# Closer attention slots, the next group's first norm one pass earlier, and 17 weight chunks split in their ring places

## The chip, the cores and the metric

One core of a Trainium2 chip runs the whole program. The metric is the device time in microseconds (us), the median of some runs; the profile is of one further execution. Its engines are PE (TensorE, with PEld for its weight loads), DVE (VectorE), ACT (ScalarE), POOL (GpSimd) and SP (SyncE, which only issues DMAs here).

## The reference

The input x is 32 sequences of 64 tokens, 256 wide, float32. A layer of cross-attention and a layer of experts follow one another, each with a residual.

```python
# attention: 16 heads of 16; context of 64 tokens, the last 16 are the DCA part
q = ln_head(layernorm(x) @ Wq + bq); k = ln_head(y_main @ Wk + bk); v = y_main @ Wv + bv
kd, vd = the same from y[-16:] with Wkv_dca
ctx = softmax(q k^T / 4) v + softmax(q kd^T / 4) vd
x = x + ctx @ Wo + bo
# experts: 32, of 96 inner columns, the 8 best by softmax, those under 0.05 dropped
h = layernorm(x); c = routing_weights(h @ gate.T)          # tokens x 32
for e in range(32):
    g, u = split(h @ w_gu[e].T); out += (silu(g) * u) @ w_d[e].T * c[:, e]
x = x + out
```

## The kernel before

Every float32 product is made of three products of rounded halves (`split_product`, lines 927 to 929): high x high, high x low, low x high. For that the expert weights are split once, into a high and a low half.

**Tiling.** The 2,048 tokens are four groups of 512. A group's attention takes tokens in two halves of 256 (`h`) and, for the probabilities, four quarters (`p`). The experts' 3,072 inner columns are 24 chunks of 128. A chunk `i` is a gate product (6 matmuls of 512 columns), an up product (6) and, two chunks later (`LAG`), a down product (6).

**Order.** All orders are written out by hand, engine by engine. After a prologue, which is group 0's attention, each pass `u` walks its 24 chunks in slots k = 0 to 71: k = 3j is chunk j's gate, 3j+1 its up, 3j+2 the down of chunk j-2. Each engine has a table `steps` that says behind which slot it does which step of the attention of group u+1. The last pass (u = 3) has experts alone. `half_transposes` (line 967) serves three kinds of transposes: x after the first norm (xn, line 590), q after its head norm (xn, line 666), and x2 after the second norm (kn, line 590).

**A chunk's chain.** PE gate into bank FF 0, ACT tanh (line 459), DVE times the gate (`gated`, line 808), which frees the bank for the next gate; PE up into FF 1, DVE times the routing shares `cb` (`shared_up`, line 815); POOL multiplies both (`hidden`, line 314); ACT makes the high half (line 468), POOL the low one (line 318); PE down.

**The attention's chains** that the prediction names: the head chain is the squares (ACT), their sums (DVE line 645), the reciprocal root by Newton steps on DVE (`head_seed`, `head_scale`, lines 559 to 566) and the key norm (line 666), behind which PE transposes keys (line 1004). The end of a pass is project_o, residual, statistics (line 576), `scale2`, second norm, transposes, logits, the router's 25 small DVE steps (lines 750 to 804) and the transposes of its weights (line 1083), which ACT copies and stores to `c_dram`; SP then loads them back as `cb`.

**The weights.** A raw chunk (384 KB, `wr`, a ring of 3) is split by ACT (high) and POOL (low) into one of five places `ws`, stored to `w_dram` (768 KB) and from there loaded into the rings `up_w` (3 places) and `dn_w` (5 places). The first 9 chunks (`EARLY`) are split in the prologue, the other 15 (`BESIDE`) beside the first pass's chunks, in two places. Each later pass loads all 24 from `w_dram`. SP's queue in a chunk's row is: the two weight loads of chunk i+2, the shares of chunk j+2, then the store of a split chunk and the next raw load.

PSUM bank `AT` has four parts X0, X1, Y0, Y1 that the attention's steps take in turn.

## Time and profile before

| | us |
|---|---|
| runs (3), median, lowest, highest | 644.84, 643.84, 646.33 |
| profiled execution, its own time | 645.65 |
| its span, first to last instruction | 643.9 |
| PE busy | 560.3 (87%) |
| DVE, ACT, POOL busy | 365.3, 215.2, 336.4 |

The span is the part of the execution's time in which instructions run, and times in the trace count from its start. A matmul's end is modelled, so "busy" says that PE had work, and not that it ran at its peak. PEclk is the granted clock as a share of 2.4 GHz. The windows, PE's waits within a window and the timeline are the views to be read.

### The profile page before, as it was taken

What the parts mean: (1) busy time and instruction counts of PE and PEld (TensorE: products, weight loads), DVE (VectorE), ACT (ScalarE), POOL (GpSimd) and SP (SyncE); (2) the same over time, 40 slices, a digit from 0 to 9 for tenths busy, and PEclk for the clock granted to TensorE, in tenths of its full rate; (3) what the DMA queues carried; (4) which work ended last, traced back from release to release, by engine and by line L of the source; (5) the groups of instructions that cost most, each with busy time, mean ns of one, the idle gap of its engine ahead of it and who ended that gap; (6) DMA issues with size and microseconds to landing.
All of it is one profiled execution on the core that took longest, in us unless ns stands there. A gap on an engine that the chain in (4) does not pass through costs nothing.

```text
span 643.9 us, 10093 instructions
## 1 busy us (share of the span) xinstructions
PE 560.3 (87%) x3688; PEld 464.2 (72%) x3688; DVE 365.3 (57%) x734; ACT 215.2 (33%) x359; POOL 336.4 (52%) x265
## 2 busy tenths in 40 slices
PE   3667775989979896999999888999999869999995
PEld 3667663867758685787888676787888658888884
DVE  5867367557723755776844656767834573334332
ACT  2444213454434322333442322353433222222221
POOL 4634404567768633445584433444773335665663
PEclk9978988989999987999999888999999899999999
DMA  6269807999999854767965554668866548988970
GB/s 243 93 270 306 273 1 223 365 318 335 308 344 328 267 163 132 215 198 219 250 220 164 164 163 142 190 199 232 257 198 170 157 132 230 270 257 248 293 209 33
DMA packets 86848, 141.27 MB, mean 219 GB/s; under 512 B 7696, under 2 KB 42640, under 8 KB 86800
## 3 DMA queue, kind: packets, MB, share of 16 engines
q1 hardware_dynamic: 84208, 137.50, 70.0%
q10 hardware_dynamic: 2592, 3.15, 1.5%
q8 instruction: 29, 0.48, 0.3%
q14 instruction: 19, 0.16, 0.1%
HBM read 117.28 MB, written 23.33 MB: 218 GB/s over the span
## 4 chain that ended last, share of the span: by engine, by line
PE 60%; DVE 22%; DMA 7%; issue 4%; SPq 2%; ACT 2%; POOL 2%; DVEq 0%; POOLq 0%; ACTq 0%
PE FF L927 16%; PE FF L929 15%; PE FF L928 15%; DMA w_dram<-ws 4%; PE AT L927 2%; PE AT L929 2%; PE AT L928 2%; PE AT L967 2%; DVE hid L815 2%; PE AT L1054 1%; PE AT L1041 1%; DMA v_dram<-v_sb 1%; DVE nw L565 1%; DVE prob L696 1%; DVE mx L689 1%
## 5 line engine op out<-in xcount | busy, mean ns | idle before, releaser
L318 POOL TENSOR_TENSOR h_lo<-hid,h_hi 128x512 fp32r<-128x512 f32 x96 | 123.6, 1287 | 172.8 <-ACT h_hi L468 172.7
L808 DVE SCALAR_TENSOR_TENSOR t_gate<-t_gate,FF 128x512 f32<-128x512 f32 x96 | 65.7, 685 | 181.1 <-ACT t_gate L459 181.0
L927 PE MATMUL FF<-x_hi,up_w 128*128 128x512 f32 x384 | 158.7, 413 | 7.4 <-DVE t_gate L808 5.0
L314 POOL TENSOR_TENSOR hid<-t_gate,hid 128x512 f32<-128x512 f32 x96 | 124.0, 1291 | 64.3 <-DVE hid L815 63.9
L928 PE MATMUL FF<-x_lo,up_w 128*128 128x512 f32 x384 | 154.0, 401 | 0.0
L929 PE MATMUL FF<-x_hi,up_w 128*128 128x512 f32 x384 | 153.8, 401 | 0.0
L459 ACT ACTIVATE t_gate<-FF 128x512 f32<-128x512 f32 x96 | 57.3, 597 | 209.7 <-PE FF L929 209.7
L927 PEld LDWEIGHTS FF<-x_hi,up_w 128*128 128x128 f32 x384 | 75.3, 196 | 24.1 <-issue 6.3
L929 PEld LDWEIGHTS FF<-x_hi,up_w 128*128 128x128 f32 x384 | 74.7, 195 | 16.8
L928 PEld LDWEIGHTS FF<-x_lo,up_w 128*128 128x128 f32 x384 | 75.4, 196 | 14.5
L815 DVE TENSOR_TENSOR hid<-FF,cb 128x512 f32<-128x512 f32 x96 | 66.1, 689 | 25.7 <-PE FF L929 20.0
L927 PE MATMUL FF<-h_hi,dn_w 128*128 128x512 f32 x192 | 78.8, 410 | 1.6 <-POOL h_lo L318 1.6
L929 PE MATMUL FF<-h_hi,dn_w 128*128 128x512 f32 x192 | 76.3, 398 | 0.0
L928 PE MATMUL FF<-h_lo,dn_w 128*128 128x512 f32 x192 | 76.3, 397 | 0.0
L468 ACT ACTIVATE h_hi<-hid 128x512 fp32r<-128x512 f32 x96 | 60.1, 626 | 22.7 <-POOL hid L314 22.7
L299 POOL TENSOR_TENSOR ws<-wr,ws 128x768 fp32r<-128x768 f32 x24 | 43.8, 1829 | 38.5 <-ACT ws L372 38.3
L927 PEld LDWEIGHTS FF<-h_hi,dn_w 128*128 128x128 f32 x192 | 37.1, 193 | 9.9 <-POOL h_lo L318 2.3
L929 PEld LDWEIGHTS FF<-h_hi,dn_w 128*128 128x128 f32 x192 | 36.9, 192 | 8.2
L928 PEld LDWEIGHTS FF<-h_lo,dn_w 128*128 128x128 f32 x192 | 37.0, 192 | 6.6
L1131 PE MATMUL FF<-con 128*128 128x128 f32 x200 | 30.1, 310 | 10.7 <-DMA par<-params 9.0
L1131 PEld LDWEIGHTS FF<-con 128*128 128x128 f32 x200 | 28.1, 223 | 12.1 <-DMA par<-params 9.0
L307 POOL TENSOR_TENSOR prob<-prob,sm 128x768 f32<-128x768 f32 (+1 forms) x32 | 32.8, 1051 | 6.4 <-DVE sm L712 6.4
(127 smaller groups left out, 706.2 us busy)
## 6 DMA issues: line engine op xcount, KB each, us to landing
up_w<-w_dram SPq DMA_DIRECT2D x96, 512.0 KB, 4.8
dn_w<-w_dram SPq DMA_DIRECT2D x96, 256.0 KB, 5.0
w_dram<-ws SPq DMA_DIRECT2D x24, 768.0 KB, 6.2
cb<-c_dram SPq DMA_DIRECT2D x64, 192.0 KB, 4.1
wr<-w_ffn SPq DMA_DIRECT2D x24, 384.0 KB, 7.7
cb<-c_dram SPq DMA_DIRECT2D x64, 128.0 KB, 4.3
cb<-c_dram SPq DMA_DIRECT2D x64, 64.0 KB, 3.8
v_dram<-v_sb ACTq DMA_DIRECT2D x4, 512.0 KB, 5.5
```

The costliest lines, as they stand in the source:

```text
L299: G.tensor_tensor(t[:, 1, :], wr[c % RAW_RING][:], t[:, 0, :].bitcast(F32), ALU.subtract)\
L307: ins = G.tensor_tensor(tile[:, :, :, a:b], tile[:, :, :, a:b], share.unsqueeze(3).broadcast_to([P, RT, 4, b - a]), ALU.mult)
L314: G.tensor_tensor(hid[i % 2][:], t_gate[i % 2][:], hid[i % 2][:], ALU.mult).then_inc(sem["h"], 1)
L318: G.tensor_tensor(h_lo[i % 3][:], hid[i % 2][:], h_hi[i % 3][:].bitcast(F32), ALU.subtract)\
L459: A.activation(t_gate[i % 2][:], G_BANK, ACT.Tanh, scale=0.5).then_inc(sem["tanh"], 1)
L468: A.activation(h_hi[i % 3][:], hid[i % 2][:], ACT.Copy).then_inc(sem["hi"], 1)
L808: V.scalar_tensor_tensor(t_gate[i % 2][:], t_gate[i % 2][:], 1.0, G_BANK, ALU.add, ALU.mult)\
L815: V.tensor_tensor(hid[i % 2][:], U_BANK, cb[i % CB_RING][:], ALU.mult).then_inc(sem["uc"], 1)
L927: T.matmul(dst, left[0], right[0], start=first, stop=False)
L928: T.matmul(dst, left[0], right[1], start=False, stop=False)
L929: return T.matmul(dst, left[1], right[0], start=False, stop=last)
L1131: T.matmul(ACC[:, 0, 0:P], ident, ident, start=True, stop=True)
```

## The change

**Weights.** `EARLY` goes from 9 to 7. The other 17 chunks are not sent to `ws` and back: ACT writes the high half straight from `wr` into the chunk's places in `up_w` and `dn_w` (`ring_high`, two chunks ahead), POOL makes the low half of the up part and DVE that of the down part (`ring_low_up`, `ring_low_down`, one chunk ahead), and SP stores both places to `w_dram` for the later passes (`keep`). Loads of the second pass wait for these stores.

**Attention.** The tables have the steps in other slots. A pass now begins with project_q and not with project_k, since the first norm of the pass's group (statistics, scale, norm), its transposes, copy and low half are done in the pass before (tables `ahead`), for group 1 in the prologue. For this x of groups 1 to 3 is loaded earlier. The second half's normalising goes from POOL to DVE. The router's transposes use Y0 in the place of X1.

```diff
-EARLY, EARLY_RING = 9, 5
-BESIDE = dict(zip((0, 1, 2, 4, 5, 6, 8, 9, 10, 12, 13, 14, 15, 16, 17), range(EARLY, CHUNKS)))
+EARLY, EARLY_RING = 7, 5
+def split_in_ring(i):
+    return EARLY <= i < CHUNKS
...
@@ SP @@
+            def keep(c):
+                sp.wait_ge(sem["up_lo"], c - EARLY + 1)
+                sp.dma_start(parts(c)[:, :, 0:UPW], up_w[c % UP_RING][:].bitcast(F32)).then_inc(s_up_kept[c % UP_RING], 16)
+                sp.wait_ge(sem["dn_lo"], c - EARLY + 1)
+                sp.dma_start(parts(c)[:, :, UPW:], dn_w[c % DN_RING][:].bitcast(F32)).then_inc(s_dn_kept[c % DN_RING], 16)
             def weights(i):
-                if i >= GROUPS * CHUNKS:
+                if i >= GROUPS * CHUNKS or split_in_ring(i):
                     return
...
+                if CHUNKS <= i < CHUNKS + UP_RING:
+                    sp.wait_ge(s_up_kept[i % UP_RING], 16 * keeps_of(UP_RING, i))
...
+                if c == 4:
+                    sp.dma_start(x1[:, TILES:, :], x[:, TILES:, :]).then_inc(sem["x_in2"], 16)
...
-                    if u == 0 and j - 1 in BESIDE:
-                        c = BESIDE[j - 1]
-                        split_store(c)
-                        if c + RAW_RING < CHUNKS:
-                            raw_load(c + RAW_RING)
+                    if u == 0 and j >= EARLY:
+                        keep(j)
+                    if u == 0 and EARLY + RAW_RING <= j + 3 < CHUNKS:
+                        raw_load(j + 3)
@@ ScalarE @@
+            def ring_high(c):
+                act.wait_ge(s_wr[c % RAW_RING], 16 * (c // RAW_RING + 1))
+                act.wait_ge(sem["up"], c - UP_RING + 1)
+                if keeps_of(UP_RING, c) > 1:
+                    act.wait_ge(s_up_kept[c % UP_RING], 16 * (keeps_of(UP_RING, c) - 1))
+                A.activation(up_w[c % UP_RING][:, 0, :], wr[c % RAW_RING][:, 0:UPW], ACT.Copy)
+                wait("down", c - DN_RING + 1)
...
+                A.activation(dn_w[c % DN_RING][:, 0, :], wr[c % RAW_RING][:, UPW:], ACT.Copy).then_inc(sem["ring_hi"], 1)
...
-                        if s == 0 and u == 0 and j in BESIDE:
-                            split_high(BESIDE[j])
+                        if s == 2 and u == 0 and split_in_ring(j + 2):
+                            ring_high(j + 2)
@@ GpSimd @@
+            def ring_low_up(c):
+                pool.wait_ge(sem["ring_hi"], c - EARLY + 1)
+                t = up_w[c % UP_RING]
+                G.tensor_tensor(t[:, 1, :], wr[c % RAW_RING][:, 0:UPW], t[:, 0, :].bitcast(F32), ALU.subtract)\
...
+                        if s == 0 and u == 0 and split_in_ring(j + 1):
+                            ring_low_up(j + 1)
@@ VectorE @@
+            def normalise(g, h, i):
+                dve.wait_ge(sem["s_rcp"], 2 * g + h + 1)
+                tile = prob[h][:, :, 4 * i:4 * i + 4, :]
+                for kind, (a, b) in enumerate(kinds):
...
+                    ins = V.tensor_tensor(tile[:, :, :, a:b], tile[:, :, :, a:b],
+                                          share.unsqueeze(3).broadcast_to([P, RT, 4, b - a]), ALU.mult)
...
+            def ring_low_down(c):
...
+            ahead = {11: [(moments1, 0)], 12: [(moments1, 1)], 13: [(scale1,)], 35: [(norm1, 0)], 36: [(norm1, 1)],
+                     65: [(x_low, 0)], 66: [(x_low, 1)]}
...
@@ TensorE @@
-                0: [(project_k, 0)], 1: [(project_k, 1)], 5: [(x_transposes, 0)], 6: [(x_transposes, 1)],
...
+                0: [(project_q, 0)], 1: [(project_q, 1)], 2: [(project_k, 0)], 3: [(project_k, 1)], 8: [(k_transposes,)],
...
+            ahead = {56: [(x_transposes, 0)], 57: [(x_transposes, 1)]}
```

The slots of TensorE's steps, before and after: project_q 9, 10 and 0, 1; project_k 0, 1 and 2, 3; key transposes 17 and 8; project_v 20, 22 and 12, 13; scores 24, 28 and 16, 20; the first probabilities' transposes 38 and 31; project_o 46, 52 and 40, 45; x2 transposes 57, 58 and 51, 52; logits 61 and 55; the router's transposes 69 and 65.

On VectorE, in the passes from the second on, the last sums of squares (ss) and the seed of the root (nw, rs) behind them. Before, in a row:

```order
L645 TENSOR_REDUCE ss<-sq_65 128x32
L645 TENSOR_REDUCE ss<-sq_66 128x32
L559 TENSOR_SCALAR nw<-ss 128x128
L560 TENSOR_SCALAR rs<-nw 128x128
L564 TENSOR_TENSOR nw<-rs 128x128
L565 SCALAR_TENSOR_TENSOR nw<-nw 128x128
L566 SCALAR_TENSOR_TENSOR rs<-nw,rs 128x128
L808 SCALAR_TENSOR_TENSOR t_gate_95<-t_gate_95,FF 128x512
```

And now:

```order
L700 TENSOR_REDUCE ss<-sq_65 128x32
L872 SCALAR_TENSOR_TENSOR t_gate_96<-t_gate_96,FF 128x512
L700 TENSOR_REDUCE ss<-sq_66 128x32
L885 TENSOR_TENSOR hid_98<-FF,cb_93 128x512
L895 COPY acc_sb<-FF 128x512
L614 TENSOR_SCALAR nw<-ss 128x128
L615 TENSOR_SCALAR rs<-nw 128x128
L619 TENSOR_TENSOR nw<-rs 128x128
```

Two chunk products and the copy of the accumulator, which waits for the last pass's down product, now lie between the sums and the seed.

On SP, in the first pass, one chunk's row. Before (ws a split chunk, wr a raw one, up_w and dn_w the rings, cb the shares):

```order
L182 DMA w_dram<-ws_107 128x1536 [waits s_split_lo]
L178 DMA wr_82<-w_ffn 128x768 [waits s_split_lo]
L193 DMA up_w_84<-w_dram 128x2x512 [waits s_up,s_ws1]
L195 DMA dn_w_91<-w_dram 128x2x256 [waits s_down]
L206 DMA cb_92<-c_dram 96x512 [waits s_uc]
L206 DMA cb_92<-c_dram 32x512
```

And now:

```order
L212 DMA w_dram<-up_w_86 256x1x512 [waits s_up_lo]
L214 DMA w_dram<-dn_w_90 256x1x256 [waits s_dn_lo]
L200 DMA wr_83<-w_ffn 128x768 [waits s_dn_lo,s_up_lo]
L244 DMA cb_94<-c_dram 32x512 [waits s_uc]
L244 DMA cb_94<-c_dram 96x512
```

The loads from w_dram are gone from the row, and the store comes out of the ring places.

On VectorE in the prologue, behind the last reciprocal of the softmax sums (sm). Before:

```order
L712 RECIPROCAL sm<-sm 128x64
L716 TENSOR_TENSOR f_lo<-AT,f_hi 128x512
L723 TENSOR_TENSOR x_49<-AT,x_49 128x512
L716 TENSOR_TENSOR f_lo<-AT,f_hi 128x512
L576 BN_STATS st<-x_49 128x6 x2
```

And now, where ten operations of the scale follow on what is shown, then the norm, and then the first correction of the context (f_lo):

```order
L767 RECIPROCAL sm<-sm 128x64
L774 TENSOR_TENSOR prob_70<-prob_70,sm 128x4x4x48
L774 TENSOR_TENSOR prob_70<-prob_70,sm 128x4x4x16
L774 TENSOR_TENSOR prob_70<-prob_70,sm 128x4x4x48
L774 TENSOR_TENSOR prob_70<-prob_70,sm 128x4x4x16
L631 BN_STATS st<-x_49 128x6 x2
L635 BN_AGGR mv<-st 128x2 x2
L631 BN_STATS st<-x_49 128x6 x2
L635 BN_AGGR mv<-st 128x2 x2
L614 TENSOR_SCALAR nw<-mv 128x4
```

Four multiplies and the whole first norm of group 1 have moved ahead of the correction.

## Rows read from the trace of the kernel before

**Rows 1.** Windows by stretch: length, busy of PE, PEld, DVE, ACT, POOL, PEclk, DMA share, GB/s

```profile
98.80:255.00 156.20, 131.95 (x838) 106.56 (x839) 90.66 (x179) 57.54 (x95) 95.66 (x71) 0.93 0.89 281
255.00:396.40 141.40, 131.74 (x874) 108.47 (x873) 88.43 (x182) 48.05 (x83) 70.83 (x57) 0.96 0.65 191
...
396.40:536.10 139.70, 130.01 (x870) 107.13 (x869) 87.54 (x178) 47.51 (x82) 69.58 (x56) 0.98 0.66 193
536.10:634.70 98.60, 98.30 (x437) 80.91 (x435) 34.85 (x51) 27.37 (x49) 60.90 (x49) 1.00 0.82 241
...
360.00:396.40 36.40, 30.33 (x134) 24.95 (x135) 20.23 (x61) 8.65 (x16) 14.72 (x12) 0.86 0.40 124
```

**Rows 2.** PE's waits in the first pass (98.8 to 255): us, times, longest

```profile
PE AT L967 <- DVE xn L590: 5.3, 1, 5.3
PE AT L1083 <- DVE combined L804: 5.2, 1, 5.2
PE FF L927 <- DVE t_gate L808: 5.0, 3, 3.0
```

**Rows 3.** PE's waits in the second pass (255 to 396.4)

```profile
PE AT L967 <- DVE kn L590: 2.8, 1, 2.8
PE AT L1019 <- DVE prob L696: 0.8, 1, 0.8
PE AT L967 <- DVE xn L590: 0.8, 2, 0.4
```

**Rows 4.** Groups by line, VectorE: xcount | busy us, mean ns | idle before

```profile
L616 DVE TENSOR_TENSOR w_raw<-w_raw,mean 128x768 f32<-128x768 f32 x1 | 1.0, 962 | 0.0
```

**Rows 5.** Timeline of the prologue: start us, us, engine, instruction [idle before <-releaser]

```profile
59.16 4.07 POOL L307 TENSOR_TENSOR prob<-prob,sm 128x768 f32<-128x768 f32 x4 [4.65 <-DVE sm L712]
...
61.45 0.55 DVE L712 RECIPROCAL sm<-sm 128x64 f32<-128x64 f32 x1
...
66.62 0.69 DVE L716 TENSOR_TENSOR f_lo<-AT,f_hi 128x512 fp32r<-128x512 f32 x1 [4.62 <-ACT f_hi L434]
...
69.72 0.38 PE L927 MATMUL AT<-w_hi,f_hi 128*128 128x256 f32 x1
...
78.48 0.75 DVE L576 BATCH_NORM_STATS2 st<-x 128x6 f32<-128x256 f32 x2
...
81.85 1.38 DVE L590 TENSOR_SCALAR kn<-x,mv,rl 128x256 f32<-128x256 f32 x4
```

**Rows 6.** Timeline around the head norms in the second pass

```profile
274.98 0.28 PE L979 MATMUL AT<-w_hi,ones_main 128*128 128x256 f32 x1
...
277.07 0.23 DVE L559 TENSOR_SCALAR nw<-ss 128x128 f32<-128x128 f32 x1 [0.46 <-DVE ss L645]
...
280.68 1.26 DVE L565 SCALAR_TENSOR_TENSOR nw<-nw 128x128 f32<-128x128 f32 x1
...
283.29 1.29 DVE L666 TENSOR_TENSOR kn<-AT,rs 128x512 f32<-128x512 f32 x2
```

**Rows 7.** Timeline around the router in the second pass

```profile
371.46 0.26 PE L929 MATMUL AT<-w_hi,x_lo 128*128 128x32 f32 x1
...
377.42 0.47 DVE L761 MAX8 r<-rt 128x8 f32<-128x32 f32 x4
...
385.60 1.26 POOL L314 TENSOR_TENSOR hid<-t_gate,hid 128x512 f32<-128x512 f32 x1 [2.32 <-DVE hid L815]
385.69 1.32 DVE L796 TENSOR_TENSOR rt<-rt 128x128 f32<-128x128 f32 x1
...
389.13 0.29 DVE L804 SCALAR_TENSOR_TENSOR combined<-rt,r 128x128 f32<-128x128 f32 x1
```

**Rows 8.** DMA issues, KB each, median us to landing, in 150:190, then in 536:634

```profile
w_dram<-ws SPq DMA_DIRECT2D x5, 768.0 KB, 11.2
...
wr<-w_ffn SPq DMA_DIRECT2D x5, 384.0 KB, 11.5
...
up_w<-w_dram SPq DMA_DIRECT2D x21, 512.0 KB, 5.3
```

More of the change, by code:

```diff
@@ L32, with loads_of, keeps_of @@
 UP_RING, DN_RING, CB_RING, RAW_RING = 3, 5, 3, 3
-EARLY, EARLY_RING = 9, 5
-BESIDE = dict(zip((0, 1, 2, 4, 5, 6, 8, 9, 10, 12, 13, 14, 15, 16, 17), range(EARLY, CHUNKS)))
-HOMES = [c % EARLY_RING if c < EARLY else c % 2 for c in range(CHUNKS)]
+EARLY, EARLY_RING = 7, 5
+HOMES = [c % EARLY_RING for c in range(EARLY)]
 FILLS = [HOMES[:c + 1].count(h) for c, h in enumerate(HOMES)]
+def split_in_ring(i):
+    return EARLY <= i < CHUNKS
+def loads_of(ring, i):
+    return sum(not split_in_ring(n) for n in range(i % ring, i + 1, ring))
+def keeps_of(ring, i):
+    return sum(split_in_ring(n) for n in range(i % ring, i + 1, ring))
 RSQRT_SEED = 0x5F3759DF
@@ L142, in build @@
     s_dn_w = [nc.alloc_semaphore(f"s_dn_w{i}") for i in range(DN_RING)]
+    s_up_kept = [nc.alloc_semaphore(f"s_up_kept{i}") for i in range(UP_RING)]
+    s_dn_kept = [nc.alloc_semaphore(f"s_dn_kept{i}") for i in range(DN_RING)]
     s_cb = [nc.alloc_semaphore(f"s_cb{i}") for i in range(CB_RING)]
@@ L176, in raw_load @@
             def raw_load(c):
-                wait("split_lo", c - RAW_RING + 1)
+                if c - RAW_RING < EARLY:
+                    wait("split_lo", c - RAW_RING + 1)
+                else:
+                    sp.wait_ge(sem["up_lo"], c - RAW_RING - EARLY + 1)
+                    sp.wait_ge(sem["dn_lo"], c - RAW_RING - EARLY + 1)
                 sp.dma_start(wr[c % RAW_RING][:], w_ffn[c]).then_inc(s_wr[c % RAW_RING], 16)
@@ L538, in _ @@
                             step(u + 1, *arg)
-                        if k == 59 and u + 2 < GROUPS:
+                        for step, *arg in ahead.get(k, ()) if u + 2 < GROUPS else ():
+                            step(u + 2, *arg)
+                        if k == 44 and u + 2 < GROUPS:
                             context_high(u + 2)
-                        if s == 0 and u == 0 and j in BESIDE:
-                            split_high(BESIDE[j])
+                        if s == 2 and u == 0 and split_in_ring(j + 2):
+                            ring_high(j + 2)
             hidden_high(GROUPS * CHUNKS - 1)
@@ L867, in _ @@
                 reciprocals(0, h)
+            normalise(0, 1, 0)
+            normalise(0, 1, 1)
+            moments1(1, 0)
+            moments1(1, 1)
+            scale1(1)
+            norm1(1, 0)
+            norm1(1, 1)
             ctx_low(0, 0)
@@ L884, in _ @@
             router_weights(0)
+            x_low(1, 0)
+            x_low(1, 1)
             steps = {
-                0: [(moments1, 0)], 1: [(moments1, 1)], 3: [(scale1,)], 4: [(norm1, 0)], 5: [(norm1, 1)],
-                6: [(key_sums, 0), (key_sums, 1)], 8: [(x_low, 0)], 9: [(x_low, 1)], 11: [(query_sums, 0)],
-                12: [(query_sums, 1), (head_seed,)], 14: [(head_scale,)], 15: [(key_norm, 0), (key_norm, 1)],
-                16: [(query_norm, 0)], 17: [(query_norm, 1)], 22: [(values, 0)], 23: [(values, 1)],
@@ L916, in _ @@
                             step(u + 1, *arg)
+                        for step, *arg in ahead.get(k, ()) if u + 2 < GROUPS else ():
+                            step(u + 2, *arg)
+                        if s == 0 and u == 0 and split_in_ring(j + 1):
+                            ring_low_down(j + 1)
             store_acc(LAST)
@@ L943, in project_k @@
                 if b == 0:
-                    wait("x2_lo", 2 * g)
+                    wait("c_sb", g)
                 else:
@@ L986, in x_transposes @@
                 else:
-                    wait("c_sb", g)
+                    wait("res", 2 * g)
                 half_transposes(xn, h, X0 + h, "xT")
@@ L1026, in p_transposes @@
                 h, i = p // 2, p % 2
-                pe.wait_ge(sem["prob"], 4 * g + p + 1)
+                pe.wait_ge(sem["prob" if h == 0 else "prob_b"], 2 * g + i + 1)
                 if p == 0:
                     pe.wait_ge(sem["s_sub"], 2 * g + 2)
-                if p == 1 and g > 1:
+                if p == 1:
                     wait("y_sum", 2 * (g - 1))
@@ L1104, in down @@
                 pe.wait_ge(sem["lo"], i + 1)
[L1105 removed]
+                if split_in_ring(i):
+                    pe.wait_ge(sem["dn_lo"], i - EARLY + 1)
+                else:
+                    pe.wait_ge(s_dn_w[i % DN_RING], 16 * loads_of(DN_RING, i))
                 if j == 0:
@@ L1200, in _ @@
                             down(i - LAG)
-                        if k == 37 and u:
+                        if k == 26 and u:
                             finish(u - 1)
@@ L1204, in _ @@
                             step(u + 1, *arg)
+                        for step, *arg in ahead.get(k, ()) if u + 2 < GROUPS else ():
+                            step(u + 2, *arg)
             for i in range(GROUPS * CHUNKS - LAG, GROUPS * CHUNKS):
```

105 lines of the change are left out of this document (61 added, 44 removed).

## The prediction, made before the changed kernel was run

> **What bounds the kernel now.** I read the busy time by stretch first [rows 1]. The reader is to see four stretches: the prologue (up to 98.8 us, what is left of the span ahead of the rows), three passes that each run a group's experts beside the next group's attention, and a last pass with experts alone. The last pass shows TensorE's pace with nothing in its way: 98.6 us for 24 chunks, 4.1 us a chunk, three slots of 1.37 us each (gate, up, down). The other passes are longer by the attention's own matmuls and by two losses. One is idle time, length less PE busy: 24.3, 9.7 and 9.7 us. The other is the clock. A granted clock of 0.93, 0.96 and 0.98 means that 2 x 0.07, 2 x 0.04 and 2 x 0.02 of the stretch ran at 1.2 GHz instead of 2.4, that is 21.9, 11.3 and 5.6 us; half of that is lost: 10.9, 5.7 and 2.8 us. So the first pass loses 35 us, the second 15, the third 12.5. More cannot be won there.
>
> Next come TensorE's waits in the first pass [rows 2] and the second [rows 3], to see which idle time belongs to which step. In the second pass 5.2 us are the transposes of the router's weights (the view has them there with the same numbers as in the first pass), 2.8 us those of the second norm, 0.8 and 0.8 us the scores and the first norm's transposes. In the first pass 5.3 us more are the first norm, 5.0 us gate products that wait for VectorE. The third pass has the same idle as the second.
>
> **Prologue.** VectorE now does four normalising multiplies, two pairs of statistics, the scale and the first norm of group 1 ahead of the first context correction. The 768-wide multiply of two SBUF operands took 0.96 us [rows 4]; the 256-wide one I put at 0.4 (below it lies a third of 0.96, above it 0.96). So 2 x (0.96 + 0.4) = 2.7 us. Statistics of one half and the scale are 3.4 us from their first row to the norm, the other half's statistics about 1.2 more, the norm 1.4 [rows 5]: 8.7 us in all. They start at 62.0 us at best, or at 63.2 when GpSimd's own normalising has ended, so the correction starts at 71.9 and ends at 72.6, where project_o began at 69.7 [rows 5]. The 4.6 us in which VectorE idled ahead of it are the cover, and it is too short: +2.8 us (+1.6 without the later start, +4 if the large x load, now ahead of it on SP's queue, lands late). What is late next is nothing else, since copy and attend ended before that. GpSimd's two splits that go away had waited for nobody. The transposes of x, two more copies and two subtractions behind the router lie beside the router's chain and x_low ends before project_q needs it: nothing, unless the router is shortened.
>
> **The head chain, moved closer.** In the program of before, seven slots lie between project_q's end and the key transposes; the last product is at 275.0 and the key norm ends at 284.58 [rows 6], so the chain needs 9.5 us, and seven slots of 1.37 (9.6 us) just cover it. Now five slots lie between project_k(1) and the key transposes: 6.8 us. 9.5 - 6.8 = 2.7 us of new idle. Two things are added within it: VectorE's copy of the accumulator (0.7 us) is ahead of the seed in the later passes, and one of the key norms stands behind a gate product. I take 3.4 us for each pass; bounds 1.5 (nothing of the old chain was waiting, which the 0.5 us of idle ahead of its seed denies) and 5. Queued behind it on TensorE are the gate and down products, and on VectorE query norm.
>
> **The end of a pass.** From o's second product to the x2 transposes there are six slots instead of five, and the halves of the norm are apart: 1.37 us more and 0.7 us for the half, against 2.8 us of idle, and at most 0.8 us is left; I take none. From the logits to the router's transposes there are ten slots instead of eight, with two sets of x transposes among them (about 0.5 us each): 3.7 us more for TensorE. In the trace the logits end at 371.7 and the weights at 389.4 [rows 7], but VectorE's part from the top-8 on is 12.0 us, without a gap. Now it can start after the chunk's up product, 5.9 us behind the logits, and ends at 17.9; TensorE arrives at 13.7 + 1.0 = 14.7. 3.2 us remain of 5.2, a part of it taken as a stall of an up product. I take 2.7. The 0.8 us of the first norm's transposes disappears; the scores' 0.8 stays (four slots before and after); values, now behind scale1 on VectorE, may cost 0.4. So the second and third passes idle 3.4 + 2.7 + 0.8 + 0.4 = 7.3 instead of 9.7 us: **-2.4 us each**. The clock: a long idle was followed by half clock (0.86 in the stretch with both [rows 1]); one long idle of two goes and the head adds one. 0.96 to 0.975 gives -2.0 us in the second pass, nothing in the third.
>
> **The weights of the first pass.** Before, 15 of 24 chunks went through ScalarE and GpSimd into a store, to HBM and back into the ring; in the middle of the pass a raw load took 11.5 us to land and a store 11.2 [rows 8], against 5.3 us for a weight load in the last pass [rows 8]. Now 17 chunks are split in their ring places. This removes 17 x 768 KB of reads, 13.4 MB of the 281 GB/s x 156.2 us = 43.9 MB. Per chunk 768 KB stored, 384 raw and 256 of shares remain, 1.44 MB, 277 GB/s at 5.2 us a chunk, the mean pace of a pass without its losses ((131.7 - 5.7) / 24). I expect landings of 6 to 8 us. The new wait is ring_high on ScalarE: for the raw load and the store of the place's last chunk, both issued in the row of the chunk three before. Raw issued some 2.6 us into the chunk, 8 us to land, 1.1 us of copies, then 1.3 us on GpSimd: 13 us for three chunks, 4.3 us a chunk, under the mean pace of 5.2 and just above the bare 4.1. Behind ring_high on ScalarE stand the tanh and the softmax, behind ring_low on VectorE the gate products. I take 4 us for the pass (bounds 0 and 15: 17 x 0.9). ScalarE's work stays (0.8 us of copy before, 1.1 now), GpSimd's sinks by 0.5 us a chunk, VectorE gains 17 x 0.4 = 7 us, hidden at 58% busy. Idle of the pass: ring 4, head 3.4, router 3, scores 0.8, values 0.4, first weight load 1.6, since it waits for shares: 13.2 instead of 24.3, **-11.1 us**. Clock 0.93 to 0.96: **-5.3 us** (bounds 0 and -9).
>
> **Sum.** 2.8 - 11.1 - 5.3 - 2.4 - 2.0 - 2.4 = -20.4 us on a span of 643.9: 623.5. The profiled execution took 645.65, 1.75 more than its span, and the median of the runs is 0.8 under it: 623.5 + 1.75 - 0.8 = **624.4 us**. The last pass is not touched.
>
> **Rivals.** *All idle goes.* If the head chain runs without the waits it had (its ops are 2.8 us alone) and the ring costs nothing, 3 us of idle stay in each pass: -21.3 - 6.7 - 6.7, clock 0.98 everywhere (-7.8 - 2.8), +2.8: 42.5 us less, **602**. For it speaks that four different idles shrink at once; against it the head chain, which had no slack. 0.22.
>
> *VectorE and GpSimd in each other's way.* At 280.7 VectorE took 1.26 us for an operation of 128 elements whose neighbours take 0.23 to 0.29, and 1.32 at 385.7, the second beside a GpSimd operation of 1.26 us that began just before it [rows 6, 7]. The change gives VectorE 17 + 4 such operations in the first pass and 4 in each other one. At 1.0 us each, half of them on the path, that is 10.5 + 2 + 2 us: **639**. For it: both stand in the chains that TensorE waits for. Against it: GpSimd has less to do. 0.12.
> "SBUF — State Buffer", section "Who interferes with whom", in the Trainium skill says that a VectorE instruction with two SBUF inputs and a GpSimd instruction that reads SBUF take one port for the whole instruction, and the later one blocks. By that rule the trace agrees at the row of 385.7, and all of the added multiplies and subtractions would be subject to it, moving normalising to VectorE included.
>
> *Slower: the ring.* ring_high stands ahead of tanh of the next chunk but one. If loads and stores take X us to land, the gate product three chunks on comes after 2.6 + X + 1.1 + 0.6 + 0.7, so a chunk takes (X + 5)/3. A chunk of the forecast's first pass is 140/24 = 5.8 us, so this decides from X = 12.4 on; from X = 16 (7.0 us, 17 x 1.2 = 20) the whole gain is used up, and at X = 19 a chunk is 8.0 us, and 17 of them cost 37 us more: **661**. For it: the full queue gave 11.5 [rows 8], and landing times grow with whatever is queued. Against it: nearly a third of the bytes is gone. 0.08.
>
> *No change.* The ring costs its upper bound (15 instead of 4, +11), the head its own in three passes (3 x 1.6 = 5), and the second pass keeps its clock (+2): **642**. This is also the case in which the round trip of the weights was not what held the first pass. 0.08.
>
> **Chances and range.** Forecast (612 to 632) 0.50; all idle goes 0.22; port 0.12; same 0.08; slower 0.08. The range 600 to 640 takes in the first two rivals' times and leaves out no change, slower, and what lies beyond the first rival. Faster by over 0.5%: 0.84; within 0.5%, about what a measurement of this kernel can tell from no change: 0.08; slower 0.08.
>
> **What would show it.** Prologue: project_o of the first half begins 2.8 us later. Passes: length 141.4 to about 137, 139.7 to 137.3, 156.2 to 140; a wait of PE for the key norm of about 3 us in each, none for the second norm, the router's halved. First pass: DMA share under 0.8, raw loads landing in 6 to 8 us, waits of ScalarE for the raw load of under 2 us. It would be wrong if ScalarE waits for the stores for more than 15 us in the first pass, or if the head's wait is absent.

## The result, and the profile after

The changed kernel takes 627.04 us (median of 4 runs, 626.07 to 627.76), the kernel before took 645.59 beside it. The ratio is 0.9708, with a 95% interval of 0.9656 to 0.9759. The profiled execution took 627.76 us, with a span of 624.7 against 643.9.

These are the passes in the changed kernel, cut at the first gated product of each as in [rows 1]: length, busy time of PE, PEld, DVE, ACT and POOL (instructions), granted clock, DMA share, GB/s.

```profile
102.90:244.80 141.90, 126.84 (x840) 102.50 (x839) 109.91 (x199) 60.76 (x115) 90.25 (x69) 0.96 0.70 218
244.80:382.30 137.50, 130.65 (x875) 107.45 (x875) 91.44 (x186) 47.97 (x84) 68.65 (x53) 0.98 0.72 211
382.30:517.00 134.70, 127.84 (x862) 105.41 (x862) 83.08 (x161) 46.13 (x80) 67.31 (x52) 0.99 0.68 201
517.00:615.60 98.60, 98.31 (x437) 80.93 (x436) 34.97 (x51) 27.41 (x49) 60.88 (x49) 1.00 0.81 240
```

Against [rows 1] the prologue is 4.1 us longer (98.8 to 102.9), the three passes are 14.3, 3.9 and 5.0 shorter, and the last one stays at 98.60: 19.1 us less in all, where the spans differ by 19.2. The reader should see two things in the first row. Idle time (length less PE busy) is 15.1 where it was 24.3, and VectorE is busy for 109.9 us where it was 90.7 of a longer pass: it has become the engine with the least room beside TensorE.

TensorE's waits in the first pass of the changed kernel (us, times, longest), to be read against [rows 2]:

```profile
PE FF L1011 <- DVE t_gate L872: 6.2, 6, 2.4
PE AT L1088 <- DVE kn L721: 4.2, 1, 4.2
PE FF L1011 <- DMA up_w<-w_dram: 1.6, 1, 1.6
PE AT L1167 <- DVE combined L868: 1.6, 1, 1.6
PE FF L1011 <- DVE hid L885: 1.2, 2, 0.6
PE AT L1103 <- DVE prob L751: 0.4, 1, 0.4
```

and in the second pass, against [rows 3]:

```profile
PE AT L1088 <- DVE kn L721: 3.5, 1, 3.5
PE AT L1167 <- DVE combined L868: 1.0, 1, 1.0
PE FF L1011 <- DVE t_gate L872: 0.7, 1, 0.7
PE FF L1011 <- DVE hid L885: 0.7, 1, 0.7
PE AT L1051 <- DVE kn L645: 0.5, 1, 0.5
```

The wait for the key norm (kn L721) is new, as forecast; the router's weights (combined) are down from 5.2 to 1.6 and 1.0, the first norm (xn) is gone, the second (kn L645) is down from 2.8 to 0.5. Nearly every wait that is left names VectorE.

The prologue's timeline on VectorE (start, us, line, operands), with the softmax multiplies, the last two of these four by themselves, the last step of group 1's norm and the context correction:

```profile
62.85 3.38 DVE L774 TENSOR_TENSOR prob<-prob,sm 128x768 f32<-128x768 f32 x4
...
64.95 1.28 DVE L774 TENSOR_TENSOR prob<-prob,sm 128x768 f32<-128x768 f32 x2
...
70.83 1.38 DVE L645 TENSOR_SCALAR xn<-x,mv,rl 128x256 f32<-128x256 f32 x4
72.13 0.68 DVE L780 TENSOR_TENSOR f_lo<-AT,f_hi 128x512 fp32r<-128x512 f32 x1
```

GpSimd's own multiplies end at 64.75. So the first two multiplies on VectorE, of 1.42 and 0.83 us, ran beside them, and the last two, 1.28 us together, ran alone.

And the DMA issues in 150:190 (KB each, median us to landing), against 11.2 and 11.5 in [rows 8]:

```profile
w_dram<-up_w SPq DMA_DIRECT2D x7, 512.0 KB, 4.1
wr<-w_ffn SPq DMA_DIRECT2D x7, 384.0 KB, 4.4
w_dram<-dn_w SPq DMA_DIRECT2D x7, 256.0 KB, 3.8
```

### The profile page after: what moved, and what is told of

It reads as the page before. It is cut to its first block, busy times and chain, and to the rows that moved or that the text cites. A ratio compares the mean times of both kernels' runs of the same rounds, so it can differ in the third digit from the quotient of the medians.

```text
span 624.7 us, 10153 instructions
## 1 busy us (share of the span) xinstructions
PE 553.7 (89%) x3688; PEld 459.2 (74%) x3688; DVE 391.9 (63%) x767; ACT 215.7 (35%) x376; POOL 319.1 (51%) x249
## 4 chain that ended last, share of the span: by engine, by line
PE 68%; DVE 24%; issue 4%; ACT 1%; DMA 1%; POOL 0%; DVEq 0%; POOLq 0%; SPq 0%; ACTq 0%
PE FF L1011 18%; PE FF L1013 17%; PE FF L1012 17%; PE AT L1011 2%; PE AT L1013 2%; PE AT L1012 2%; PE AT L1051 2%; PE AT L1125 2%; PE AT L1103 2%; DVE prob L751 2%; DVE nw L619 1%; PE AT L1138 1%; DVE nw L620 1%; DVE prob L774 1%; PE AT L1088 1%
## 5 line engine op out<-in xcount | busy, mean ns | idle before, releaser
L358 POOL TENSOR_TENSOR hid<-t_gate,hid 128x512 f32<-128x512 f32 x96 | 126.3, 1315 | 92.5 <-DVE hid L885 92.5
L872 DVE SCALAR_TENSOR_TENSOR t_gate<-t_gate,FF 128x512 f32<-128x512 f32 x96 | 65.6, 684 | 140.2 <-ACT t_gate L511 139.9
L1012 PE MATMUL FF<-x_lo,up_w 128*128 128x512 f32 x384 | 152.3, 397 | 0.0
L1011 PEld LDWEIGHTS FF<-x_hi,up_w 128*128 128x128 f32 x384 | 73.7, 192 | 32.0 <-issue 9.7
L1013 PEld LDWEIGHTS FF<-x_hi,up_w 128*128 128x128 f32 x384 | 73.6, 192 | 16.2
L1012 PEld LDWEIGHTS FF<-x_lo,up_w 128*128 128x128 f32 x384 | 73.7, 192 | 13.3
L1011 PE MATMUL FF<-h_hi,dn_w 128*128 128x512 f32 x192 | 76.9, 401 | 1.6 <-POOL h_lo L362 1.6
L1013 PE MATMUL FF<-h_hi,dn_w 128*128 128x512 f32 x192 | 75.3, 392 | 0.0
L1011 PEld LDWEIGHTS FF<-h_hi,dn_w 128*128 128x128 f32 x192 | 36.2, 189 | 9.4 <-POOL h_lo L362 2.3
L1013 PEld LDWEIGHTS FF<-h_hi,dn_w 128*128 128x128 f32 x192 | 36.2, 189 | 7.8
L1088 PE MATMUL AT<-con,kn 128*128 128x128 f32 x32 | 7.3, 406 | 18.5 <-DVE kn L721 18.5
L343 POOL TENSOR_TENSOR up_w<-wr,up_w 128x512 fp32r<-128x512 f32 x17 | 23.2, 1365 | 0.8 <-ACT dn_w L423 0.8
```

The lines of the kernel that those rows point to most:

```text
L343: G.tensor_tensor(t[:, 1, :], wr[c % RAW_RING][:, 0:UPW], t[:, 0, :].bitcast(F32), ALU.subtract)\
L358: G.tensor_tensor(hid[i % 2][:], t_gate[i % 2][:], hid[i % 2][:], ALU.mult).then_inc(sem["h"], 1)
L872: V.scalar_tensor_tensor(t_gate[i % 2][:], t_gate[i % 2][:], 1.0, G_BANK, ALU.add, ALU.mult)\
L1011: T.matmul(dst, left[0], right[0], start=first, stop=False)
L1012: T.matmul(dst, left[0], right[1], start=False, stop=False)
L1013: return T.matmul(dst, left[1], right[0], start=False, stop=last)
```

## Experiments: each part of the change alone

**Weights alone.** The attention tables, the prologue and the normalising are as before.

```diff
-            split_low(7)
             normalise(0, 1, 0)
             normalise(0, 1, 1)
-            split_low(8)
...
+                        if s == 0 and u == 0 and split_in_ring(j + 1):
+                            ring_low_down(j + 1)
```

> The kernel before with the weight part of the change alone (7 chunks ahead, 17 split in their ring places; attention slots, prologue norm and normalising as before). If the weights' round trip and the DMA load were about half of what the first pass lost: first pass 156.2 to about 148 us, DMA share from 0.89 to under 0.75, second and third pass at their old 141.4 and 139.7, total about 638 us. If the weight part alone carries the whole gain of the first pass (14 us): 631. If it does nothing without the new slots: 645, with TensorE waiting for the first norm 5 us and for gated products 5 us or more as before.

Measured: 638.97 us, ratio 0.9883 (0.9811 to 0.9955). The second and third pass idle for 9.7 us as before, but took 142.7 and 141.3 us, at a clock of 0.95 and 0.96. Over a whole execution the kernel before itself varies between 0.946 and 0.964, so this loss is not put down to the edit. Its first pass:

```profile
99.50:246.10 146.60, 129.02 (x838) 104.87 (x839) 103.52 (x195) 60.99 (x115) 92.44 (x73) 0.94 0.71 224
```

It is 9.6 us shorter, 6.7 of them idle time. Of TensorE's waits in the first pass of the kernel before, those for gated products fell from 5.0 to 2.9 us and that for the first norm from 5.3 to 3.7; the wait for the key norm (2.4) and that for a weight load (1.1) are gone.

**Slots alone.** The weights go their old way: into a separate place, to HBM and back into the ring.

```diff
+            ahead = {56: [(x_transposes, 0)], 57: [(x_transposes, 1)]}
...
             split_low(7)
-            normalise(0, 1, 0)
-            normalise(0, 1, 1)
             split_low(8)
```

> The kernel before with the attention part of the change alone (new slots, first norm a pass ahead, half of the normalising on VectorE); the weights go their old way through a store and back. Second and third pass should be those of the changed kernel, 137.5 and 134.7 us, so 9 us shorter than before. Prologue 4 us longer. First pass: 8 us less idle from the norms, but DMA share stays near 0.89 and ScalarE, which must wait for the last store of the shared place before it writes the second group's x2, gets there about 5 slots early: 152 to 154 us. Total about 637. Rival, the slots carry all of the first pass too: first pass 142, total 628.

Measured: 645.42 us, ratio 1.0012 (0.9974 to 1.0049). Its three passes:

```profile
107.10:262.90 155.80, 131.28 (x834) 105.34 (x833) 96.20 (x182) 56.48 (x95) 92.96 (x67) 0.91 0.87 281
262.90:398.60 135.70, 128.86 (x874) 106.20 (x873) 91.48 (x185) 47.88 (x83) 68.71 (x53) 0.99 0.68 200
398.60:535.10 136.50, 129.67 (x863) 106.63 (x863) 83.29 (x161) 46.27 (x81) 67.29 (x52) 0.97 0.69 197
```

So one part alone is worth 1.2%, the other nothing, and both together 2.9%. The second and third pass give their 9 us by the slots alone. The prologue loses nearly all of them again, being 8.3 us longer than before and not 4, and the first pass gives 0.4 us where the changed kernel's gave 14.3. In the prologue VectorE's four multiplies meet GpSimd's two splits (VectorE, then GpSimd):

```profile
63.02 6.65 DVE L724 TENSOR_TENSOR prob<-prob,sm 128x768 f32<-128x768 f32 x4
```

```profile
64.89 4.50 POOL L300 TENSOR_TENSOR ws<-wr,ws 128x768 fp32r<-128x768 f32 x2
```

The same four took 3.38 us in the changed kernel, where GpSimd has nothing from 64.75 on. In the first pass the place to look at is ScalarE. Its wait for stores in the kernel before, and in this one:

```profile
ACT ws L372 <- DMA w_dram<-ws: 24.2, 9, 7.4
```

```profile
ACT ws L371 <- DMA w_dram<-ws: 39.0, 8, 8.6
```

ScalarE copies into a place whose last content must first have been stored, and behind that copy stand its tanh and its squares. The trace shows such a wait reach TensorE:

```profile
122.52 0.84 ACT L371 ACTIVATE ws<-wr 128x768 fp32r<-128x768 f32 x1 [8.39 <-DMA w_dram<-ws]
...
123.95 0.69 DVE L822 SCALAR_TENSOR_TENSOR t_gate<-t_gate,FF 128x512 f32<-128x512 f32 x1 [2.88 <-ACT t_gate L459]
...
126.49 1.97 PE L1030 MATMUL AT<-con,kn 128*128 128x128 f32 x8 [7.68 <-DVE kn L671]
```

ScalarE waits 8.39 us, its tanh follows the copy, the gated product follows the tanh, and the key norm stands behind the gated product on VectorE: TensorE waits 7.7 us for it (4.2 in the changed kernel). In the same way a wait of 8.62 us that ends at 179.07 ends in one of 2.68 us of TensorE at 181.26. Besides, TensorE waits 5.5 us in this pass for loads of weights (1.6 in the changed kernel). The ring part takes away the wait for stores and most of these loads; ScalarE's only wait for a transfer in the changed kernel's first pass is 0.6 us, for a raw load. So both parts together are worth more than their sum at two places: the first pass is 14.3 us shorter where the parts alone give 9.6 and 0.4, and the prologue 4.1 longer where they cost 0.7 and 8.3.

In the kernel before, most waits of this kind stay on ScalarE. The longest one does not:

```profile
189.32 0.84 ACT L372 ACTIVATE ws<-wr 128x768 fp32r<-128x768 f32 x1 [7.38 <-DMA w_dram<-ws]
...
191.51 0.77 PE L927 MATMUL FF<-x_hi,up_w 128*128 128x512 f32 x1 [3.01 <-DVE t_gate L808]
```

With one of 0.51 us at 116.63 these are the waits of TensorE that the timelines trace straight back to a store: 3.5 us of the 24.3.

**The stores twice.** Was it the bytes that held the first pass?

```diff
-                sp.dma_start(parts(c)[:, :, 0:UPW], up_w[c % UP_RING][:].bitcast(F32)).then_inc(s_up_kept[c % UP_RING], 16)
+                for w in (w_dram, w_spare):
+                    sp.dma_start(parts(c, w)[:, :, 0:UPW], up_w[c % UP_RING][:].bitcast(F32)).then_inc(s_up_kept[c % UP_RING], 16)
...
-                sp.dma_start(parts(c)[:, :, UPW:], dn_w[c % DN_RING][:].bitcast(F32)).then_inc(s_dn_kept[c % DN_RING], 16)
+                for w in (w_dram, w_spare):
+                    sp.dma_start(parts(c, w)[:, :, UPW:], dn_w[c % DN_RING][:].bitcast(F32)).then_inc(s_dn_kept[c % DN_RING], 16)
```

> The changed kernel with each split chunk stored twice, the second time to a spare place in HBM (17 x 768 KB, 13.4 MB more in the first pass, all on SP's queue). By the prediction's own formula a chunk takes (X + 5)/3 us with X the landing time of a raw load; X was 4.4 us where 6 to 8 were predicted. DMA share in the first pass 0.70 to about 0.92. If the ring has the room that its missing waits suggest: X grows to 8 or 9 us, still under 12.4, first pass 0 to 3 us longer, total 627 to 630. Rival, the first pass goes by its bytes (the kernel before had about as many): X over 12, first pass 8 to 14 us longer, 636 to 641.

Measured: 635.17 us, ratio 0.9874 (0.9795 to 0.9952). Its first pass, the raw loads in 150:190, and ScalarE's wait for them in the pass:

```profile
102.10:245.40 143.30, 126.52 (x841) 101.49 (x839) 106.48 (x200) 61.13 (x115) 91.53 (x69) 0.98 0.92 297
```

```profile
wr<-w_ffn SPq DMA_DIRECT2D x6, 384.0 KB, 5.3
```

```profile
ACT up_w L421 <- DMA wr<-w_ffn: 43.7, 13, 5.4
```

With more traffic than the kernel before (297 GB/s against 281, share 0.92 against 0.89) the first pass is 1.4 us longer than the changed kernel's and still 12.9 shorter than before. The raw loads land in 5.3 us, where they took 11.5 and where I expected 8 or 9. So the bytes alone did not hold the old pass. ScalarE waits for the raw loads for 43.7 us, more than the 24.2 it waited for stores before, and TensorE hardly sees it. The longest of them is 5.4 us; the sum of ScalarE's waits does not tell what a pass loses. The loads land quickly but are issued late. SP issues from 148.18 to 236.31 with no gap over 0.3 us, one raw load every 6.0 to 6.9 us in 159 to 186. The total is higher than I expected mostly because of the second pass (141.7 us instead of 137.5), at whose start the spare stores stand ahead of the shares on SP's queue; the third is 136.4 instead of 134.7, at a clock of 0.97 instead of 0.99. TensorE in the second:

```profile
PE FF L1013 <- DVE hid L887: 6.0, 2, 5.4
```

## Experiments: the prologue

```diff
             moments1(1, 0)
+            ctx_low(0, 0)
             moments1(1, 1)
             scale1(1)
             norm1(1, 0)
             norm1(1, 1)
-            ctx_low(0, 0)
```

> The changed kernel; on VectorE in the prologue only one half's statistics of group 1 stay ahead of the first context correction, the other half's, the scale and the norm come behind it. If the norm ahead of the correction is what the prologue lost: the correction starts near 68.5 us instead of 72.1, TensorE's 2.4 us of idle there goes with the low clock behind it, and the total is 3 to 4 us less, about 623.5. Rival, the prologue is held by something else (GpSimd's normalising, the splits): under 1 us less, 626.5.

Measured: 624.73 us, ratio 0.9667 (0.9602 to 0.9732), 2.3 us under the changed kernel. The intervals overlap, so the working of the gain rests on the traces. The correction starts at 67.9 instead of 72.1, and the 2.4 us of idle are gone; the second norm's transposes come 4.3 us earlier (83.1 instead of 87.4), but the router's transposes only 1.9. What lies between, in this kernel and in the changed one (columns as above):

```profile
83.00:98.50 15.50, 14.01 (x68) 12.32 (x68) 8.22 (x47) 2.59 (x5) 0.00 (x0) 0.67 0.01 2
```

```profile
87.00:100.40 13.40, 11.24 (x68) 9.64 (x69) 8.56 (x48) 2.59 (x5) 0.00 (x0) 0.87 0.01 2
```

The same 68 products at a granted clock of 0.67 instead of 0.87: two thirds of this stretch ran at 1.2 GHz. The clock took back half of what the reordering gave. The other kernels of this document bear this out. In the seven with the changed kernel's order here the clock in 87 to 100.4 is 0.85 to 0.87, and the router's transposes start between 99.4 and 101.6; in the four with this edit the clock in 83 to 98.5 is 0.67, and they start between 98.5 and 99.2. Why the clock is lower with the edit stays open.

## Experiments: the head chain

**Two slots later.** From the key transposes on, every number in the tables is raised by two; VectorE's head scale and its key and query norms keep their numbers (6 to 9).

```diff
-                9: [(q_transposes, 0)], 10: [(q_transposes, 1)], 12: [(project_v, 0)], 13: [(project_v, 1)],
+                11: [(q_transposes, 0)], 12: [(q_transposes, 1)], 14: [(project_v, 0)], 15: [(project_v, 1)],
```

> The changed kernel with every attention step from the key transposes on two slots (2.7 us) later, in three passes, so that seven slots and not five lie between the last key product and the key transposes, as before. Theory, the five slots were too short for the head chain: the wait of TensorE for the key norm goes from 4.2, 3.6 and 3.6 us to 0.8 to 1.4 each, nothing else is late at the end of a pass, total 7 to 9 us less, about 619. Rival, the wait comes back at another place (the router's transposes or the next pass's first shares), since the end of the pass is two slots nearer: under 2 us less, 625 to 627.

Measured: 627.8 us, ratio 0.9725 (0.9656 to 0.9795): no gain, as the rival said, but not at the place that it named. The second pass:

```profile
PE FF L1011 <- DVE t_gate L872: 4.7, 4, 1.8
PE AT L1051 <- DVE kn L645: 2.0, 2, 1.8
```

The wait for the key norm is gone entirely, and gated products and the second norm have taken its place. VectorE's timeline shows the first of them: the scale's rounds, all ahead of the gated product (L872), with one operation of 1.26 us among neighbours of 0.29, beside a GpSimd operation from 259.10 to 260.44:

```profile
258.99 0.29 DVE L620 SCALAR_TENSOR_TENSOR nw<-nw 128x128 f32<-128x128 f32 x1
259.32 1.26 DVE L621 SCALAR_TENSOR_TENSOR rs<-nw,rs 128x128 f32<-128x128 f32 x1
...
261.60 0.69 DVE L872 SCALAR_TENSOR_TENSOR t_gate<-t_gate,FF 128x512 f32<-128x512 f32 x1
```

In the changed kernel the same product starts at 261.28, just as late, and is hidden behind the wait for the key norm, which ends at 263.82. The others I put down to the shift itself, which the next run bears out: by two slots, each later step moves to another third of its chunk, and stands otherwise to VectorE's gated and up products.

**Three slots later,** a whole chunk, without another edit:

> The changed kernel with every attention step from the key transposes on three slots later, and the head's scale left whole, as it is in the changed kernel. It stands between the changed kernel (idle of TensorE in the second and third pass 6.8 us each) and the one with the scale cut in two (4.6). If the shift does the work and the cut hardly any: no wait for the key norm, a wait for a gated product of 0.9 to 1.3 us in its place, idle 4.6 to 5.0, total 620 to 621. Rival, the cut is what let the gated products through: they wait 1.8 us and more in each pass, as with the shift by two, idle 5.5 to 6.5, total 623 to 625.

Measured: 618.48 us, ratio 0.957 (0.9496 to 0.9643). **Three slots later and the scale in two:**

```diff
-                6: [(head_scale,)], 7: [(key_norm, 0)], 8: [(key_norm, 1)],
+                6: [(head_scale,)], 7: [(head_scale,), (key_norm, 0)], 8: [(key_norm, 1)],
```

where each head_scale now makes one Newton round, and a gated product lies between the two.

> The changed kernel with every attention step from the key transposes on three slots (a whole chunk) later, and the head's scale cut in two: one Newton round ahead of the next gated product on VectorE, one behind it. Theory, two slots more took the wait for the key norm away but VectorE then had the whole head chain ahead of a gated product, and a shift by two set every later step to another third of its chunk; a shift by three keeps these, and the cut lets the gated product through. Idle of TensorE 6.8 to about 3.5 us in the second and third pass and 15 to 11 in the first, total 9 to 12 us under the changed kernel, about 616. Rival, the idle is VectorE's work in whatever order and stays as gated products that come late: 625 to 628.

Measured: 619.92 us, ratio 0.9589 (0.9516 to 0.9662). The second pass of the one with the scale whole, then of the one with the scale cut:

```profile
PE FF L1011 <- DVE t_gate L872: 2.5, 2, 1.8
```

```profile
PE FF L1012 <- DVE t_gate L872: 1.5, 2, 0.9
PE FF L1012 <- DVE hid L885: 1.1, 2, 0.7
```

The shift does the work: the second and third pass are 134.1 and 131.7 us, against 137.5 and 134.7, with idle of 5.2 and 5.1. The cut takes 1.0 us from the gated products, gives 0.4 of it to the next product, and leaves 4.6; the two totals can't be told apart. The first pass, 144.3 us without the cut and 141.4 with it, gained nothing from the shift: its head wait went, and later gated products (9.0 us instead of 6.2) took its place in the one, later loads (3.7 instead of 1.6) in the other.

## Experiments: VectorE and GpSimd in the first pass

In the changed kernel's first pass, where normalising of both engines meets, VectorE shows

```profile
162.78 3.07 DVE L774 TENSOR_TENSOR prob<-prob,sm 128x768 f32<-128x768 f32 x2
...
172.36 4.30 DVE L645 TENSOR_SCALAR xn<-x,mv,rl 128x256 f32<-128x256 f32 x4
```

beside GpSimd, busy without a gap from 159.44 to 172.38 and again from 172.58 to 176.51. Two multiplies take 1.28 us where the engines don't meet, in the prologue, and all four operations of the norm 1.38. Here one of the four took 0.40 us and three took 1.37 to 1.39; these three began at 172.68, 173.99 and 175.28, each 0.1 us behind a GpSimd operation of 1.33 or 1.34 (172.58, 173.87, 175.17). Two remedies, each by moving work to GpSimd.

**Both low parts of the ring on GpSimd:**

```diff
                             ring_low_up(j + 1)
+                            ring_low_down(j + 1)
```

> The changed kernel with both low parts of a chunk split in its ring place on GpSimd (17 subtractions of 128 x 256, 0.4 to 1.5 us each on VectorE, move). If VectorE's work in the first pass, with the blocking by GpSimd in it, is what makes gated products late there (6.2 us in 6 waits): VectorE's busy time 110 to about 98 us, these waits to 2 to 4 us, total 2 to 5 us less, 623. Rival, the ring's low parts are on the path through GpSimd (the hidden product and its low part stand behind them): 627 or more, with TensorE waiting for up weights or low hidden parts.

Measured: 630.5 us, ratio 0.9779 (0.9721 to 0.9836). This is 3.5 us over the changed kernel; the intervals overlap, but all four runs (629.87 to 631.66) lie above all of its own. Of the difference the first pass has 2.5, and the third, which the edit does not touch, 1.7 at a clock of 0.97 instead of 0.99. TensorE's waits in its first pass:

```profile
PE FF L1015 <- DVE t_gate L878: 4.1, 2, 2.9
PE FF L1015 <- DVE hid L891: 3.8, 2, 3.3
...
PE FF L1015 <- POOL up_w L343: 0.8, 1, 0.8
```

Gated products gain 2.1 us as expected, the up products (hid) lose 2.6, and a new wait for GpSimd appears. **The second half's normalising on GpSimd:**

```diff
-            steps = {28: [(normalise, 0, 0)], 31: [(normalise, 0, 1)]}
+            steps = {28: [(normalise, 0, 0)], 31: [(normalise, 0, 1)], 33: [(normalise, 1, 0)], 36: [(normalise, 1, 1)]}
```

> The changed kernel with the second half's normalising in the three passes back on GpSimd (slots 33 and 36); in the prologue it stays on VectorE. In the first pass the four multiplies took VectorE 6.5 us beside GpSimd's own, where 2.7 were expected. If two engines that take turns at these operations are what costs: one wait of 2 us for a gated product goes in the first pass, nothing changes in the others, total 1 to 3 us less, 625. Rival, it is the better division all the same: the second half's transposes wait for GpSimd, 1 to 2 us in each pass, 629 to 632.

Measured: 629.46 us, ratio 0.976 (0.9696 to 0.9825), not to be told from the changed kernel. Its first pass is 140.8 us, 1.1 shorter, and the second and third are 137.8 and 134.7; the prologue, of which nothing was touched, came out 1.2 longer in this execution. The waits for gated products fell from 6.2 to 4.8 us, and one of 1.7 us for GpSimd's low half of the up weights appeared. Work moved between the two engines buys nothing that a measurement of the whole kernel shows. That it is the engines' taking turns that makes the gated products late is argued from the starts and durations above; no run has the same work without it.

## Experiments: what can be had together

> The changed kernel with three edits that were run apart: the prologue's norm behind the first context correction, the shift by three slots, and the head's scale cut in two. If the gains add (2.3 us and 7 to 8 us): 617 us, ratio to the kernel before 0.955. Rival, the clock gives one of them back, as it gave back 2 of 4 us in the prologue: 619.

Measured: 617.57 us, ratio 0.9561 (0.95 to 0.9621), idle of 14.3, 4.6 and 4.7 us in the passes. With the third chunk's weights issued ahead of the shares (`weights(LAG)` before `shares(u, 0)` in the first row):

> The last one, and SP issues the third chunk's weights ahead of the first pass's first shares, whose wait for the router's result stood ahead of them. The 1.6 to 3.7 us in which TensorE waits for up weights at the start of the first pass should go if the issue order is the cause: total 1.5 to 3.5 us less than the last, 614 to 615. Rival, those loads land late since many transfers are under way (5.5 us for the third chunk, 9.9 for the fourth): the wait moves to the fourth chunk or to the shares, less than 1 us.

Measured: 617.35 us, ratio 0.9556 (0.9496 to 0.9616). TensorE's waits in the first pass without this edit, then with it:

```profile
PE FF L1012 <- DVE t_gate L872: 6.1, 6, 2.4
PE FF L1012 <- DMA up_w<-w_dram: 3.6, 2, 2.0
```

```profile
PE FF L1015 <- DVE t_gate L875: 9.3, 8, 2.4
```

The wait for the load is gone, all 3.6 us of it, and 3.2 us more of waits for gated products stand in its place; the pass is 140.5 instead of 141.0. This is neither theory: the load was late, but VectorE was hardly earlier. With the ring's low part behind the up product on VectorE (`s == 2` instead of `s == 0`):

> The last one, and VectorE's low part of a chunk split in its ring place stands behind the up product of the chunk before instead of ahead of its gated product. If VectorE's queue order is what makes gated products late in the first pass (6.2 us in 6 waits): these to 3 us or less, total 2 to 4 us less than the last, 612. Rival, the subtraction blocks or is blocked by GpSimd wherever it stands, or the raw loads that wait for it come later: the same within 1 us, or 1 to 2 us more.

Measured: 617.1 us, ratio 0.9549 (0.9489 to 0.961), waits for gated products 8.2 us in 5. This is the rival's result. The last three can't be told from each other. They are 9.5 to 9.9 us under the changed kernel, and their intervals end below where its own begins; the order of VectorE's queue in the first pass changes which of its results is late, not how much in all.

## Why the prediction was right, and where it was not

The forecast of 624.4 us lies 2.6 under the median of 627.04, in the likeliest case and in the range. The sum is closer than its terms, which is in part luck: against the forecast the prologue came 1.3 us longer, the passes 2.1 and 0.5 longer and 2.6 shorter, and these misses mostly cancel.

- **Passes.** 140 was forecast for the first and 141.9 came; 137 and 137.5 for the second; 137.3 and 134.7 for the third. The first pass lost 9.2 us of idle (11.1 forecast), and its clock went from 0.93 to 0.96 as put: (0.07 x 156.2) - (0.04 x 141.9) = 5.3 us. No mechanism stood behind that figure, and the whole-run clock of the kernel before varies by 0.018 between executions. The third gained 1.4 us by its clock (0.98 to 0.99) where nothing was allowed for.
- **Head chain.** 3.4 us a pass forecast, 4.2, 3.5 and 3.5 measured; the shift shows that this wait was the five slots. But "all idle goes" was argued against only by this chain. The runs show that behind it stand VectorE's gated products, so that even with the slots given back 4.6 to 5.2 us stay.
- **Router.** "I take 2.7" was 1.6 in the first pass and 1.0 (with 0.7 for an up product) in the others, where the sum of the first pass had put 3; scores 0.4 for 0.8; values nothing for 0.4. The second norm, put at no wait, kept 0.5 and a gated product's 0.7.
- **Prologue.** The step missed by size, +4.1 for 2.8. The correction starts at 72.13 where 71.9 was worked out. The multiplies took 3.38 us for 2.7, and the 0.7 are in the two that ran beside GpSimd. The first product of project_o starts at 72.96 where it started at 69.72, 3.2 us later. What the step left out is what followed: after 2.39 us of idle the products of project_o ran at 1.2 GHz (0.41 us each instead of 0.28). From project_o to the second norm's transposes, before and now:

```profile
69.70:82.60 12.90, 8.63 (x97) 7.75 (x92) 6.54 (x25) 2.20 (x4) 2.42 (x2) 1.00 0.68 215
```

```profile
72.90:87.40 14.50, 10.17 (x92) 9.34 (x92) 6.54 (x25) 2.20 (x4) 1.29 (x1) 0.88 0.01 1
```

That is 1.6 us more. From there to the router's transposes both kernels take 13.0 us, at 0.87.

- **The ring.** The term was 4 us, and 6.2 us of late gated products and 1.2 of late up products came, though not through the wait that it was worked out from; smaller waits for the router, the scores and the values made up for 2.2 us of the difference, which is luck. ScalarE waits 0.6 us for a raw load. What is late is VectorE: with its 17 low parts on GpSimd the gated products' 6.2 us became 4.1. And the step behind the term failed: it explained the old first pass by its traffic, with landings of 6 to 8 us forecast from 277 GB/s. The middle of the pass moved 251 GB/s and they were 4.4, and with more bytes than before still 5.3, in a pass of 143.3 us. What held the old pass is shown only in part. The gain of 9.6 us by the weight part alone is spread over the first norm, the key norm, gated products and loads; ScalarE's waits for stores, 24.2 us, reach TensorE directly in 3.5. More places for the split chunks in the kernel before would have tried them by themselves, and that was not run.
- **Port.** This rival's mechanism is there, at 0.74 us for the median low part (0.41 to 1.50) where 1.0 was put, but its place was wrong in part: it also struck the norm (L645), with one SBUF tensor to read. Its instructions of 128 x 256 took 0.40 to 1.39 us, median 1.08, for the eight of the later groups' first norm. "SBUF — State Buffer", section "Who interferes with whom", in the Trainium skill says that tensor_scalar can enter a mode that takes the shared ports too. By that rule the trace agrees at the row of 172.36 (4.30 us for four), and the rival should have counted it.
- **Slower by the ring.** The formula (X + 5)/3 gives 3.1 us a chunk at X = 4.4 and 3.4 at 5.3, so by it the ring was never near its bound of 5.8, and that the doubled stores lengthened the first pass by 1.4 us alone agrees with it. But the formula counts from the issue of the raw load, and has nothing for an issue that is late: ScalarE's waits of 43.7 us with the stores doubled are not in it.

Open is why landings took 11.5 us before and 5.3 with the stores doubled, at 329 and 345 GB/s in the same 40 us. That fewer transfers were under way at a time in the second, since SP was held back by its own issuing, is argued from SP's timeline and was not tried.

## What to carry to other kernels

Read every engine's waits in the pass that loses most, not TensorE's alone, and follow each long one to TensorE before it is counted: 39.0 us of waits for stores on ScalarE held TensorE up for 10 in one kernel and 24.2 us for 3.5 in another, and with 43.7 us of waits for loads a pass grew by 1.4. Two parts of a change that free and fill the same queue are to be judged together, since here one gave 1.2%, the other nothing, and both 2.9%. When a chain hand-placed in slots gets room, give it whole periods of the pattern (three slots here), and look at what the removed wait was hiding.

## What was not expected of the hardware

- Landing times of the same 384 KB load were 11.5 us and 5.3 us in two kernels that both kept the DMA engines busy at over 0.9 in that stretch, the faster one with more bytes (345 GB/s against 329).
- Taking 2.4 us of idle time, with the low clock behind it, out of the prologue left the stretch that followed at 1.2 GHz for longer: the granted clock there fell from 0.87 to 0.67, in all four kernels with that edit, and half of 4 us was given back. In the full passes it went the other way, and less idle came with a higher clock (0.98 to 0.99 and 1.00).
- VectorE lost most of the time in which GpSimd worked beside it: two multiplies took 1.28 us alone, the four took 3.38 with GpSimd beside the first 1.9 us, and 6.65 with GpSimd beside all of them; a norm of four operations took 1.38 us alone and 4.30 beside GpSimd.
